# A three-layer interaction kernel: chunk 1's layer 0 inside chunk 0's layer 1, another order of VectorE's first products, one warm-up, and a last sum made partly on VectorE

### What is the reference?

```python
# x: (512, 40, 16); three layers, o = 128 outputs each, half = 64
prev, direct = x, []
for w, b in ((w0, b0), (w1, b1), (w2, b2)):
    h = prev.shape[1]                       # 40, then 64, then 64
    out = jnp.einsum('bhd,bmd,ohm->bod', prev, x, w.reshape(o, h, m)) + b[None, :, None]
    out = jax.nn.relu(out)
    prev = out[:, :half]
    direct.append(out[:, half:])
feat = jnp.concatenate(direct, axis=1).sum(-1)
return feat @ wl.T                          # (512, 1)
```

### What was edited?

TensorE sums the first seven steps of chunk 0's layer 1, then chunk 1's layer 0, then the last three steps. Chunk 0's layer 1 sums in a bank `acc1_first`, which layer 2 (`acc2`) uses afterwards, so chunk 1's layer 1 in `acc1` no longer waits until chunk 0's is evacuated. ScalarE evacuates chunk 0's layer 1 in turn 0 in place of ahead of chunk 1's layer 0. VectorE's products up to turn 1 are written out in another order; layer 2's first product comes behind all of chunk 1's layer 1. Steps 8 and 9 of chunk 0 are in three parts; in chunk 1, step 4 takes the place of step 3 in `WHOLE`. The warm-up matmuls go from four to one. For the first 480 results VectorE multiplies the sums with the last weights and adds them, TensorE sums over partitions in one product with ones, and ScalarE copies it.

```diff
-WHOLE = {0: tuple(range(SPLITS)), 1: (0, 1, 2, 3), CHUNKS - 1: (5, 8)}
+WHOLE = {0: tuple(range(SPLITS - 2)), 1: (0, 1, 2, 4), CHUNKS - 1: (5, 8)}
-WARM_UPS, WARM_UPS_LATER = 4, 3
+WARM_UPS, WARM_UPS_LATER = 1, 3
+BEFORE_SPLIT = 7
...
-        acc2 = pb("acc2", [128, HALF])
+        acc1_first = pb("acc1_first", [128, CHUNK])
+        acc2 = acc1_first[:, 0:HALF]
...
@@ VectorE
-            for s in range(3, SPLITS):
-                product1(0, s)
-            for k in range(PAIRS):
-                product0(1, k)
-            product2(0, 0)
-            product1(1, 0)
-            product1(1, 1)
-            for c in range(CHUNKS + 1):
+            for s in range(3, BEFORE_SPLIT + 1):
+                product1(0, s)
+            product0(1, 0)
+            product1(0, 8)
+            product0(1, 1)
+            product1(0, 9)
+            product0(1, 2)
+            product0(1, 3)
+            for s in range(4):
+                product1(1, s)
+            product1(1, 4)
+            product0(2, 0)
+            product0(2, 1)
+            product1(1, 5)
+            product1(1, 6)
+            product0(2, 2)
+            product0(2, 3)
+            product1(1, 7)
+            product1(1, 8)
+            product1(1, 9)
+            product2(0, 0)
+            sum01(0)
+            product2(0, 1)
+            product2(0, 2)
+            product2(0, 3)
+            product1(2, 0)
+            product1(2, 1)
+            for c in range(1, CHUNKS):
                 turn(c)
-            dve.wait_ge(y_done, 1)
-            nc.vector.tensor_copy(y_sb[:, 0:B - CB], y_most).then_inc(y_copied, 1)
-            dve.wait_ge(y_done, 2)
-            nc.vector.tensor_copy(y_sb[:, B - CB:B], y_last).then_inc(y_copied, 1)
+            most = B - CB
+            dve.wait_ge(feat01_done, CHUNKS + 1)
+            nc.vector.tensor_scalar(y_parts[:, :], feat01[:, 0:most], wl_sb[:, 0:1], None,
+                                    ALU.mult).then_inc(y_parts_made, 1)
+            nc.vector.scalar_tensor_tensor(y_parts[:, :], feat01[:, CB:B], wl_sb[:, 1:2], y_parts[:, :],
+                                           ALU.mult, ALU.add).then_inc(y_parts_made, 1)
+            for h in range(2):
+                rows = slice(H * h, H * (h + 1))
+                of = y_parts[rows, :].rearrange("p (q h b) -> p q h b", h=2, b=CB // 2)[:, :, h, :]
+                nc.vector.scalar_tensor_tensor(
+                    of, feat2[rows, 0:LAST * CB // 2].rearrange("p (q b) -> p q b", b=CB // 2),
+                    wl_sb[rows, 2 + 3 * h:3 + 3 * h], of, ALU.mult, ALU.add).then_inc(y_parts_made, 1)
+            sum2(LAST)
+            dve.wait_ge(y_last_done, 1)
+            nc.vector.tensor_copy(y_sb[:, B - CB:B], y_last).then_inc(y_last_copied, 1)
...
@@ ScalarE
+            def sums_of_1(q):
+                return acc1_first if q == 0 else acc1
...
-                inner = 0 < c < CHUNKS
+                inner = c < CHUNKS
                 if inner:
                     side_a1(c)
                 hi(c + 1, 2)
+                if c == 0:
+                    hi(c + 1, 3)
...
-            evacuate1(0)
+            high_part(8)
+            high_part(9)
             evacuate0(1)
             own_to_psum(2)
             for c in range(CHUNKS + 1):
                 turn(c)
+            act.wait_ge(y_most_done, 1)
+            nc.scalar.copy(y_sb[:, 0:B - CB], y_most).then_inc(y_most_copied, 1)
...
@@ TensorE
-                if s == 0 and q >= 1:
+                acc = acc1_first if q == 0 else acc1
+                if s == 0 and q >= 2:
                     pe.wait_ge(prev1_made[1], q)
...
-            for s in range(SPLITS):
+            for s in range(BEFORE_SPLIT):
                 sums1(0, s)
             for k in range(PAIRS):
                 sums0(1, k)
+            for s in range(BEFORE_SPLIT, SPLITS):
+                sums1(0, s)
...
+            pe.wait_ge(y_parts_made, 4)
+            nc.tensor.matmul(y_most, ones[:, :], y_parts[:, :], start=True, stop=True).then_inc(y_most_done, 1)
+            nc.tensor.matmul(y_last, wl_sb[:, 0:1], feat01[:, B - CB:B], start=True, stop=False)
+            nc.tensor.matmul(y_last, wl_sb[:, 1:2], feat01[:, B:B + CB], start=False, stop=False)
+            pe.wait_ge(feat2_done, CHUNKS)
+            sums = feat2[:, LAST * CB // 2:]
+            nc.tensor.matmul(y_last[:, 0:CB // 2], wl_sb[:, 2:3], sums, start=False, stop=False)
+            nc.tensor.matmul(y_last[:, CB // 2:], wl_sb[:, 5:6], sums, start=False, stop=True).then_inc(y_last_done, 1)
```

More of the change, by code:

```diff
@@ L107, in cin_kernel @@
         y_sb = direct01[0:1, 0:B]
+        ones = sb("ones", [128, 1])
+        y_parts = sb("y_parts", [128, B - CB])
         w0b_raw = z2[0:P0, 0:T0 * O]
@@ L153, in cin_kernel @@
         feat2_done = sem("feat2_done")
-        y_done = sem("y_done")
-        y_copied = sem("y_copied")
+        ones_made = sem("ones_made")
+        y_parts_made = sem("y_parts_made")
+        y_most_done = sem("y_most_done")
+        y_last_done = sem("y_last_done")
+        y_most_copied = sem("y_most_copied")
+        y_last_copied = sem("y_last_copied")
         y_stored = sem("y_stored")
@@ L288, in _ @@
                     load_fields(c + 2, 1)
-            sp.wait_ge(y_copied, 1)
+            sp.wait_ge(y_most_copied, 1)
             sp.dma_start(out[:, 0:B - CB], y_sb[:, 0:B - CB]).then_inc(y_stored, 16)
-            sp.wait_ge(y_copied, 2)
+            sp.wait_ge(y_last_copied, 1)
             sp.dma_start(out[:, B - CB:B], y_sb[:, B - CB:B]).then_inc(y_stored, 16)
@@ L382, in p2 @@
                 def p2(g):
-                    if c < CHUNKS and (c, g) != (0, 0):
+                    if c < CHUNKS:
                         product2(c, g)
                 p1(2)
-                if c > 0:
-                    p0(0)
-                    p0(1)
+                p0(0)
+                p0(1)
                 p1(3)
                 p1(4)
-                if c == 0:
-                    p0(0)
-                    p0(1)
                 p2(0)
@@ L405, in turn @@
                 p1(9)
-                if c >= 1:
-                    sum2(c - 1)
+                sum2(c - 1)
                 p2(2)
@@ L413, in _ @@
             nc.vector.memset(direct01[:, :], 0.0).then_inc(zeros_made, 1)
+            nc.vector.memset(ones[:, :], 1.0).then_inc(ones_made, 1)
             for i, (a, b) in enumerate(HALVES0):
@@ new lines, in _ @@
+            product1(1, 7)
+            product1(1, 8)
+            product1(1, 9)
+            product2(0, 0)
+            sum01(0)
[5 more added lines that the diff above has]
+            for c in range(1, CHUNKS):
+                turn(c)
+            dve.wait_ge(small_here, 64)
+            most = B - CB
+            dve.wait_ge(feat01_done, CHUNKS + 1)
+            nc.vector.tensor_scalar(y_parts[:, :], feat01[:, 0:most], wl_sb[:, 0:1], None,
+                                    ALU.mult).then_inc(y_parts_made, 1)
@@ new lines, in _ @@
+            dve.wait_ge(y_parts_made, 1)
+            nc.vector.scalar_tensor_tensor(y_parts[:, :], feat01[:, CB:B], wl_sb[:, 1:2], y_parts[:, :],
+                                           ALU.mult, ALU.add).then_inc(y_parts_made, 1)
+            dve.wait_ge(y_parts_made, 2)
+            dve.wait_ge(feat2_done, LAST)
+            for h in range(2):
[4 more added lines that the diff above has]
+                    wl_sb[rows, 2 + 3 * h:3 + 3 * h], of, ALU.mult, ALU.add).then_inc(y_parts_made, 1)
@@ L523, in side_a1 @@
                     act.wait_ge(z2_made, PIECES * (q - 1) + 3)
-                side_a(1, acc1, prev1, prev1_made)
+                side_a(1, sums_of_1(q), prev1, prev1_made)
             def direct1(q):
                 act.wait_ge(feat01_done, q + 1)
-                direct(1, acc1, direct1_out)
+                direct(1, sums_of_1(q), direct1_out)
             def side_b1(q, quadrant):
@@ L532, in side_b1 @@
                     act.wait_ge(z2_made, PIECES * q)
[L533 to L539, removed]
+                side_b(1, sums_of_1(q), prev1, prev1_made, quadrant)
             def evacuate2(q):
@@ L562, in turn @@
                     side_b1(c, 1)
-                hi(c + 1, 3)
+                if c > 0:
+                    hi(c + 1, 3)
                 if inner:
@@ L642, in sums1 @@
                         at, of, first = tile(t)
-                        last = nc.tensor.matmul(acc1[:, :], w1_raw[:, of], z1[:, slot, at], start=first,
+                        last = nc.tensor.matmul(acc[:, :], w1_raw[:, of], z1[:, slot, at], start=first,
                                                 stop=done and t == SPLIT - 1)
@@ L651, in sums1 @@
                     at, of, first = tile(t)
-                    nc.tensor.matmul(acc1[:, :], w1_hi[:, of], z1_hi[:, slot, at], start=first, stop=False)
-                    nc.tensor.matmul(acc1[:, :], w1_lo[:, of], z1_hi[:, slot, at], start=False, stop=False)
```

(9 more changed lines are left out.)

### Where does the old version spend its time?

The page is one execution under the profiler, slowest core; times in us unless marked ns, Lnnn a source line. Parts: engine busy times, 40 slices in busy tenths (PEclk is TensorE's granted clock), DMA queues, the critical chain, the costliest instruction groups (busy, mean ns, idle before and its releaser), DMA issues.

```text
span 492.4 us, 6750 instructions
## 1 busy us (share of the span) xinstructions
PE 482.7 (98%) x2476; PEld 312.8 (64%) x2476; DVE 442.3 (90%) x329; ACT 314.1 (64%) x402; POOL 347.8 (71%) x152
## 2 busy tenths in 40 slices
PE   8997979999999999999999999999999999999998
PEld 3443446676776667677666667766666776766764
DVE  2595999999998999999999999999999999997874
ACT  1326378595866759586675958667595866758340
POOL 1040387987879698787969878796987879698600
PEclk9999999999999999999999999999999999999999
DMA  7999664555636455653546465353556535051000
GB/s 214 254 241 252 171 203 143 183 186 175 182 101 212 120 169 166 182 180 102 204 120 178 156 184 182 105 199 121 172 162 183 187 103 176 1 162 53 0 1 0
DMA packets 23552, 74.95 MB, mean 152 GB/s; under 512 B 4191, under 2 KB 5456, under 8 KB 21472
## 3 DMA queue, kind: packets, MB, share of 16 engines
q1 hardware_dynamic: 22688, 74.13, 50.0%
q10 hardware_dynamic: 832, 0.40, 0.4%
HBM read 74.51 MB, written 0.00 MB: 151 GB/s over the span
## 4 chain that ended last, share of the span: by engine, by line
PE 91%; DVE 3%; ACT 2%; issue 2%; DMA 1%; SPq 1%; DVEq 0%; ACTq 0%
PE acc L677 27%; PE acc L618 18%; PE acc L652 13%; PE acc L653 13%; PE acc L657 13%; PE acc L643 4%; DVE z L322 2%; PE acc L709 1%; PE prev L704 1%; ACT prev L487 1%; DMA fields<-xf 1%; DVE z L313 1%; ACT z_hi L469 0%; ACT prev L480 0%; ACT prev L481 0%
## 5 line engine op out<-in xcount | busy, mean ns | idle before, releaser
L445 POOL TENSOR_TENSOR z_lo<-z,z_hi 128x1024 fp32r<-128x1024 f32 x144 | 340.9, 2392 | 94.1 <-ACT z_hi L469 93.7
L322 DVE TENSOR_TENSOR z<-prev,fields 128x1024 f32<-128x1024 f32 (+2 forms) x224 | 366.5, 1676 | 32.2 <-ACT prev L481 19.5
L469 ACT CAST z_hi<-z 128x1024 fp32r<-128x1024 f32 x144 | 151.0, 1049 | 73.5 <-PE acc L657 41.2
L677 PE MATMUL acc<-z,w_sb 128*64 128x256 f32 x1280 | 141.4, 380 | 0.0
L677 PEld LDWEIGHTS acc<-z,w_sb 128*64 128x64 f32 x1280 | 90.6, 137 | 49.3 <-issue 5.3
L652 PE MATMUL acc<-z_hi,w_hi 128*128 128x512 f32 x288 | 120.7, 419 | 0.4 <-ACT prev L487 0.4
L653 PE MATMUL acc<-z_hi,w_lo 128*128 128x512 f32 x288 | 112.4, 390 | 0.0
L618 PE MATMUL acc<-z,w_sb 120*128 120x512 f32 x224 | 99.1, 592 | 0.0
L657 PE MATMUL acc<-z_lo,w_hi 128*128 128x512 f32 x288 | 89.3, 391 | 2.6 <-POOL z_lo L445 2.6
L487 ACT ACTIVATE prev<-acc,bias_sb 32x512 f32<-32x512 f32 x128 | 82.5, 644 | 2.5
L618 PEld LDWEIGHTS acc<-z,w_sb 120*128 120x128 f32 x224 | 42.4, 190 | 48.1 <-issue 46.5
(11 more groups left out here) (38 smaller groups left out, 66.3 us busy)
## 6 DMA issues: line engine op xcount, KB each, us to landing
shifted<-xs SPq DMA_DIRECT2D x45, 384.0 KB
fields<-xf SPq DMA_DIRECT2D x32, 512.0 KB, 5.2
fields<-xf SPq DMA_DIRECT2D x16, 1024.0 KB, 5.2
fields<-xf SPq DMA_DIRECT2D x32, 256.0 KB, 6.3
shifted<-xs SPq DMA_DIRECT2D x45, 96.0 KB
own<-xs SPq DMA_DIRECT2D x16, 192.0 KB
shifted<-xs SPq DMA_DIRECT2D x15, 192.0 KB
own<-xs SPq DMA_DIRECT2D x16, 48.0 KB
```

Of the source, the lines that this page charges most:

```text
L322: return nc.vector.tensor_tensor(z.rearrange("p (t n) -> p t n", n=CHUNK), prev[:, None, :].to_broadcast([128, b - a, CHUNK]), slot[:, at ...
L445: nc.gpsimd.tensor_tensor(z1_lo[:, slot, :], z1[:, slot, :], z1_hi[:, slot, :].bitcast(fp32), ALU.subtract).then_inc(z1_lo_made, 1)
L469: nc.scalar.copy(z1_hi[:, n % RING1, :], z1[:, n % RING1, :]).then_inc(z1_hi_made, 1)
L677: last = nc.tensor.matmul(acc[H * h:H * (h + 1), :], w2_sb[:, j * H:(j + 1) * H], z2[:, at:at + HALF], start=g == 0 and t == a, stop=g == ...
```

### How fast was the old version?

| | |
|---|---|
| time, median of 3 runs | 494.39 us (493.94 to 494.68) |
| the profiled execution's own time | 494.22 us |
| its span | 492.4 us |
| PE busy | 482.7 us, 98% |
| DVE busy | 442.3 us, 90% |
| ACT busy | 314.1 us, 64% |
| POOL busy | 347.8 us, 71% |
| chain of waits, share by engine | PE 91%, DVE 3%, ACT 2%, issue 2%, DMA 1% |
| granted TensorE clock | 1.00 over the span |

### What happened to the run time?

Slower: a run takes 0.94% more time than it did.

| | before | changed |
|---|---|---|
| time, median of 6 runs | 494.48 us (493.94 to 495.01) | 499.12 us (497.03 to 501.26) |
| ratio to before, 95% interval | | 1.0094 (1.0072 to 1.0116) |
| the profiled execution's own time | 494.22 us | 497.03 us |
| its span | 492.4 us | 495.2 us |
| PE busy | 482.7 us | 479.2 us |

What follows compares the result with a forecast made beforehand. TensorE was taken as the limit over most of the span, with gains only where it waits, in the first 75 us and at the end: 494.4 - 4.8 - 0.8 - 1.4 - 0.3 = 487.1 us, range 484.3 to 490.5.

Steps and rivals of the forecast that it cites:

- The middle: Around chunk 0's layer 1 and chunk 1's layer 0: hidden evacuation and separate bank free at most 6.4 us, counted 4.8 us.
- The strongest way to slower: Chunk 2's field loads released later, VectorE and GpSimd lose their lead, TensorE waits in many chunks: 497 us; slower 0.06.
- Two more steps in three parts: In the first 75 us: two more split steps at 1.36 us instead of 1.74 us save 0.8 us.
- The end: After the last big matmul: one 480-column product, copied by ScalarE, and four small matmuls; store some 1.4 us earlier.
- One warm-up: At the start: expansion may begin 2 us earlier, but at the lower clock and perhaps without weights; counted 0.3 us.

### Why was the prediction wrong?

**Main cause of the measured outcome.** The change made VectorE finish layer 2's second product of chunk 0 only behind all ten layer 1 products of chunk 1. That product releases the loads of chunk 2's fields. The last of them landed at 73.1 us instead of 70.9, so VectorE stood idle for 4.2 us and began chunk 2's layer 1 at 73.23 us instead of 70.94; ScalarE (whose queue has the evacuation of chunk 1's layer 1 behind the rounding of chunk 2's first product) was held up with it, and TensorE, 8.4 us ahead by then, waited 11.0 us, in which its granted clock fell from 1.00 to 0.50. With only the two layer 2 products put ahead of the last three of chunk 1, the changed kernel took 492.9 us, 0.9973 of the time before (0.9956 to 0.9989), against 1.0094 (1.0072 to 1.0116) as changed: 6.0 us from that order by the ratios, 4.1 us by the traces counted from the start of chunk 0's layer 1. With only the loads released earlier it took 495.5 us (1.0028), 3.3 us less, although the last load then took 12.0 us to land instead of 6.2. With the old order of chunks 0 and 1 and the rest of the start and the end as changed it took 493.2 us (0.9961).

**The middle: TensorE's idle places come free, at most 6.4 us, of which 4.8 us are counted.** The step that failed. Instead of giving 4.8 us and 0.8 us more from two steps in three parts, the stretch from chunk 0's layer 1 to chunk 3's layer 0 became 5.3 us longer in the trace (72.8 us against 67.6). What was said of TensorE was right and even larger: it reached the end of chunk 0's layer 2 at 74.2 us instead of 82.6. But the count asked only how much work VectorE has, and took its lead over TensorE for granted. In the kernel before, TensorE was already meeting a chain that doesn't run through it: the landing of chunk 2's fields, VectorE's first product of chunk 2, ScalarE's rounding and then its evacuation of chunk 1's layer 1, which let TensorE go on at 82.99 us, after a wait of 0.39 us. A lead on TensorE is worth only what this chain gains, and the chain lost 2.3 us. The prediction took VectorE to work without a gap past 80 us; in the trace of before it waits there for the load for only 0.14 us (70.80 to 70.94 us), and this was the place. That the chain was the limit shows where ScalarE evacuated first: TensorE's long wait fell from 11.0 to 3.2 us, and still 494.9 us (1.0011) were measured, since waits for the low parts and a late field load came in its place.

**The strongest way to slower: the field loads are released later, the lead is lost for good, 497 us.** The right link, with too small a chance (0.06) and the wrong reach. It bites once, at chunk 2, and not in many chunks: the chunks behind it take 28.6 us each in both kernels. That the measured 499.1 us lie near its 497 us is luck. The prediction put VectorE's 3.4 us product into its sum, but not the load that hangs on the product after it, which went out at 64.6 instead of 62.7 us and held VectorE until 73.2.

**The clock was left out in the middle.** The prediction spoke of it only for the start. In the wait of 11.0 us the granted clock fell from 1.00 to 0.50 (2.4 to 1.2 GHz) and stayed there until about 90 us; the stretch up to chunk 3's layer 0 took 9.2 us instead of 6.95. With that wait filled by matmuls without use, the clock stayed at 1.00 and the stretch took 6.95 us again: 2.2 us in the traces (by the times 1.4 us, not clear of noise). The Trainium skill, "TensorE: Matmul & The Clock Gate", section "HAM oscillation — how this bites in real kernels", describes bursts that begin at the lower clock after each wait for data; the trace agrees, with 0.50 granted for the matmuls behind the wait of 11.0 us.

**Two more steps in three parts save 0.8 us.** Plausible in TensorE's work (a whole step's four matmuls take 1.72 us, a split step 1.36), but worth nothing: it only made the lead longer that was then waited off. No run has this part alone.

**The end gives 1.4 us.** Right: from the last big matmul to the first store it is 1.6 us instead of 3.3, and in six of the seven traces with the new end everything behind chunk 3's layer 0 is 1.7 us shorter; the seventh waits there for low parts.

**One warm-up gives 0.3 us.** Not measurable as a gain, and no part of the loss: with four warm-ups the changed kernel took 498.2 us (1.0078), within the interval around 1.0094. But the start became uneven. With four, two traces start chunk 0's layer 1 at 22.35 and 22.38 us; with one, six traces start it between 20.72 and 24.00 us. The expansion, TensorE's first work on the input, now begins when the input lands, 3.98 to 5.47 us, and its first matmuls run at half the pace, in the trace of the changed kernel 0.86 us from one weight load to the next until 7.4 us and 0.43 us from 8.2 us on (the profile's row gives the clock as 1.00 there all the same). In the latest start, 24.00 us, the profile has ScalarE's first evacuation wait for a small load as well: it begins at 21.28 us, 1.1 us after TensorE's sum was ready.

**What stays open.** The trace of the changed kernel is of its fastest run, 497.0 us, and explains 2.8 us; the median is 2 us above. The uneven start can be part of it: the traced run began chunk 0's layer 1 0.7 us earlier than the kernel with four warm-ups, which was traced at 498.4 us and starts chunk 2's layer 1 1.2 us later, at 86.5 us. No slower run of the changed kernel itself was traced. Open too is why, with TensorE's wait filled, four of ten runs took 500.3 to 502.3 us and six 495.0 to 495.9. And no run shows a gain from TensorE's new order: with VectorE's two products put right it measured 0.9973 of the time before, with the old order, the new end and one warm-up 0.9961.

### What carries over to other kernels?

Before counting idle time of the limiting engine as gain, follow what lets it go on at the next meeting point: in the trace of before it waited there for only 0.39 us, and this small wait, with VectorE's of 0.14 us for a load at the head of that chain, was the sign that a second chain was as long as the first. When products are reordered, look at what each one releases (a buffer, and with it a load), not only at who reads it. And in a queue that runs in order, work that is ready should not stand behind work that hangs on a DMA; but moving it helps only if the engines behind it have products ready.

### What was not expected of the hardware?

The clock fell after a short wait and fell late: in the kernel with VectorE's order changed, TensorE had nothing from 78.8 to 80.9 us, 2.1 us, and the clock was at 1.00 until 82 us and at 0.57 from 82 to 85 us, when matmuls ran back to back. In the kernel before, a wait of 2.75 us (45.8 to 48.5 us) left the clock at 1.00. What came ahead differs: there TensorE had worked from 22.35 to 45.8 us without a gap, while in the kernel with VectorE's order changed it had waited four times, 0.7 to 1.7 us each, between 60 and 70 us. The length of one wait did not tell in these traces whether the clock would fall; whether the earlier waits decided it was not tested.

Releasing loads 7.5 us earlier brought VectorE only 2.5 us (1.68 us idle instead of 4.22), since they then met others: the DMA engines were 100% busy from 60 to 68 us, and the last of the four field loads landed after 12.0 us. In the changed kernel the same load, issued after a stretch at 16%, landed after 6.2 us, and in the kernel before after 5.9 us. So what was late in the changed kernel was the release and hardly the transfer.
